# Feed-forward weights in one transfer behind both x chunks, later query and key weights in one, and the casts dealt out anew

### What does this kernel compute?

```python
def ffn(x):                                  # w_*: int32, scale 1/127
    h = silu(x @ wg.T) * (x @ wu.T)          # 128 -> 384
    return h @ wd.T                          # 384 -> 128
def attention(x):                            # 16 heads of 64, causal
    xn = layernorm(x) * ln_gamma + ln_beta
    q, k, v = split(xn @ w_qkv.T, 3)
    return softmax(mask(q * 64 ** -0.5 @ k.T)) @ v @ w_out.T + b_out
x = x + 0.5 * ffn(layernorm(x))              # x: (8, 512, 128) f32
x = x + attention(layernorm(x))
x = x + 0.5 * ffn(layernorm(x))
```

### Which lines change?

Both chunks of x are issued first, then all feed-forward weights (gates, ups, downs: 9 blocks of 128 columns) in one transfer with one semaphore. The query and key weights of pairs 0 and 1 keep a transfer of their own; those of pairs 2 to 7 come in one. The arrays in HBM are laid out to match: a row of the feed-forward weights has 4.5 KB where it had 1.5, a row of the later query and key weights 6 KB where it had 2, and a row of x is 1 KB cut out of a row of 2 KB. GpSimd casts gates and downs back to back, before the second norm's power; the ups are cast by ScalarE after the high part of chunk 0, and no longer by VectorE.

```diff
--- before.py
+++ after.py
@@ -35,11 +35,12 @@
 
 
 def build_program(nc):
-    x_d = nc.dram_tensor("x", [CHUNKS * P, CT], FP32, kind="ExternalInput").ap()
-    wffn_d = nc.dram_tensor("w_ffn", [3 * P, HID], I32, kind="ExternalInput").ap()
+    x_d = nc.dram_tensor("x", [P, QT * P], FP32, kind="ExternalInput").ap()
+    wffn_d = nc.dram_tensor("w_ffn", [P, WJ * P], I32, kind="ExternalInput").ap()
     vec_d = nc.dram_tensor("vectors", [P, 2], FP32, kind="ExternalInput").ap()
     bout_d = nc.dram_tensor("b_out", [P, CT], FP32, kind="ExternalInput").ap()
-    wqk_d = nc.dram_tensor("w_qk", [len(GROUPS) * P, PAIRS * 2 * P // len(GROUPS)], FP32, kind="ExternalInput").ap()
+    wqk_d = [nc.dram_tensor("w_qk0", [P, 4 * P], FP32, kind="ExternalInput").ap(),
+             nc.dram_tensor("w_qk1", [P, (PAIRS * 2 - 4) * P], FP32, kind="ExternalInput").ap()]
     wv_d = nc.dram_tensor("w_v", [HEADS // VGROUP * P, SEQ], FP32, kind="ExternalInput").ap()
     wo_d = nc.dram_tensor("w_o", [P, PAIRS * P], FP32, kind="ExternalInput").ap()
     out_d = nc.dram_tensor("out", [P, QT * P], FP32, kind="ExternalOutput").ap()
@@ -162,8 +163,8 @@
             return bank[HJ + j][:, c * CT:(c + 1) * CT] if f == 0 else b_gu[c][j][:, CT:]
 
         x_loaded = [sem("ld_x0"), sem("ld_x1")]
-        ffn_loaded = [sem("ld_ffn0"), sem("ld_ffn1"), sem("ld_ffn2")]
-        vectors_loaded, qk_loaded = sem("ld_vec"), [sem(f"ld_qk{i}") for i in range(len(GROUPS))]
+        ffn_loaded = sem("ld_ffn")
+        vectors_loaded, first_qk_loaded, other_qk_loaded = sem("ld_vec"), sem("ld_qk0"), sem("ld_qk1")
         v_loaded, o_loaded, bias_loaded = [sem("ld_v0"), sem("ld_v1")], sem("ld_o"), sem("ld_bias")
         ident_ready, mask_ready, constants_ready = sem("ident_ready"), sem("mask_ready"), sem("constants_ready")
         gate_weights_ready, up_weights_ready, down_weights_ready = sem("gate_weights_ready"), sem("up_weights_ready"), sem("down_weights_ready")
@@ -216,28 +217,19 @@
                 return dram[i * P:(i + 1) * P, :]
 
             def load_x(c):
-                sp.dma_start(chunk(xres, c), block_of(x_d, c)).then_inc(x_loaded[c], 16)
-
-            def load_ffn(i):
-                cols = slice(i * HID, (i + 1) * HID)
-                sp.dma_start(wffn_i[:, cols], block_of(wffn_d, i)).then_inc(ffn_loaded[i], 16)
-
-            def load_qk(i):
-                sp.dma_start(wqk[:, group_cols(i)], block_of(wqk_d, i)).then_inc(qk_loaded[i], 16)
+                sp.dma_start(chunk(xres, c), chunk(x_d, c)).then_inc(x_loaded[c], 16)
+
 
             def load_v(g):
                 sp.dma_start(wv[:, value_cols(g)], block_of(wv_d, g)).then_inc(v_loaded[g], 16)
 
             load_x(0)
-            load_ffn(0)
             load_x(1)
-            load_ffn(1)
-            load_ffn(2)
+            sp.dma_start(wffn_i[:, :], wffn_d).then_inc(ffn_loaded, 16)
             sp.dma_start(vec[:, :], vec_d).then_inc(vectors_loaded, 16)
-            load_qk(0)
+            sp.dma_start(wqk[:, 0:4 * P], wqk_d[0]).then_inc(first_qk_loaded, 16)
             load_v(0)
-            for i in range(1, len(GROUPS)):
-                load_qk(i)
+            sp.dma_start(wqk[:, 4 * P:], wqk_d[1]).then_inc(other_qk_loaded, 16)
             sp.dma_start(bout[:, :], bout_d).then_inc(bias_loaded, 16)
             load_v(1)
             sp.dma_start(wo[:, :, :].rearrange("p n d -> p (n d)"), wo_d).then_inc(o_loaded, 16)
@@ -273,24 +265,22 @@
                 weights_rest(group_cols(i))
 
             def qk_weights(i):
-                pool.wait_ge(qk_loaded[i], 16)
+                pool.wait_ge(other_qk_loaded, 16)
                 pool.tensor_copy(wqk_hi[:, group_cols(i)], wqk[:, group_cols(i)]).then_inc(wqk_hi_ready, 1)
                 qk_weights_lo(i)
 
             pool.wait_ge(constants_ready, 1)
             factors(0)
             pool.wait_ge(normed_ready[0], 1)
-            pool.wait_ge(ffn_loaded[0], 16)
+            pool.wait_ge(ffn_loaded, 16)
             pool.tensor_copy(wffn[:, 0:HID], wffn_i[:, 0:HID]).then_inc(gate_weights_ready, 1)
+            pool.tensor_copy(wdown[:, :], wffn_i[:, 2 * HID:]).then_inc(down_weights_ready, 1)
             factors(1)
 
-            pool.wait_ge(normed_ready[0], 2)
-            pool.wait_ge(ffn_loaded[2], 16)
-            pool.tensor_copy(wdown[:, :], wffn_i[:, 2 * HID:]).then_inc(down_weights_ready, 1)
             factors(CHUNKS)
 
             pool.wait_ge(normed_ready[0], CHUNKS + 1)
-            pool.wait_ge(qk_loaded[0], 16)
+            pool.wait_ge(first_qk_loaded, 16)
             pool.tensor_copy(wqk_hi[:, pair_cols(1)], wqk[:, pair_cols(1)]).then_inc(first_wqk_hi_ready, 1)
             pool.wait_ge(first_wqk_hi_ready, 1)
             weights_rest(pair_cols(1))
@@ -352,7 +342,7 @@
                 act.activation(h_f[:, i, :], gate_bank(f, chunk_of(m), j), ACT.Silu, scale=SCALE_INT8).then_inc(silu_ready, 1)
 
             def qk_weights_hi(i):
-                act.wait_ge(qk_loaded[i], 16)
+                act.wait_ge(other_qk_loaded, 16)
                 cols = group_cols(i)
                 act.activation(wqk_hi[:, cols], wqk[:, cols], ACT.Copy).then_inc(wqk_hi_ready, 1)
 
@@ -369,6 +359,8 @@
             scaled_input(0)
             normed(0)
             input_hi(0)
+            act.wait_ge(ffn_loaded, 16)
+            act.activation(wffn[:, HID:2 * HID], wffn_i[:, HID:2 * HID], ACT.Copy).then_inc(up_weights_ready, 1)
             silu(0, 0)
             normed(1)
             silu(0, 1)
@@ -576,8 +568,6 @@
             variances(1, FFN_EPS)
             input_lo(0)
             centred(1)
-            dve.wait_ge(ffn_loaded[1], 16)
-            dve.tensor_copy(wffn[:, HID:2 * HID], wffn_i[:, HID:2 * HID]).then_inc(up_weights_ready, 1)
             normed(1)
             for j in range(HJ):
                 hidden(0, j)
@@ -815,7 +805,7 @@
             def early_products(c):
                 pe.wait_ge(xa_ready, c + 1)
                 if c == 0:
-                    pe.wait_ge(qk_loaded[0], 16)
+                    pe.wait_ge(first_qk_loaded, 16)
                 for i, (into, done, ready) in enumerate(((b_q0, early_q_done, early_q_ready), (b_k0, early_k_done, early_k_ready))):
                     if c == 1:
 
@@ -1061,14 +1051,15 @@
     gate_up = [np.asarray(w).T for w in (L0_ffn_w_gate, L0_ffn_w_up)]
     down = np.asarray(L0_ffn_w_down).reshape(P, HJ, P).transpose(2, 1, 0).reshape(P, HID)
     repeated = {
-        "w_ffn": np.ascontiguousarray(np.concatenate(gate_up + [down], axis=0)),
+        "w_ffn": np.ascontiguousarray(np.concatenate(gate_up + [down], axis=1)),
         "vectors": np.ascontiguousarray(np.stack([np.asarray(v) for v in (L0_attn_ln_gamma, L0_attn_ln_beta)], axis=1)),
         "b_out": np.ascontiguousarray(np.tile(np.asarray(L0_attn_b_out), (P, TC))),
-        "w_qk": np.ascontiguousarray(w_qkv[0:2].transpose(3, 1, 0, 2).reshape(P, len(GROUPS), -1).transpose(1, 0, 2).reshape(len(GROUPS) * P, -1)),
+        "w_qk0": np.ascontiguousarray(w_qkv[0:2, 0:2].transpose(3, 1, 0, 2).reshape(P, -1)),
+        "w_qk1": np.ascontiguousarray(w_qkv[0:2, 2:].transpose(3, 1, 0, 2).reshape(P, -1)),
         "w_v": np.ascontiguousarray(w_qkv[2].transpose(2, 0, 1).reshape(P, HEADS // VGROUP, SEQ).transpose(1, 0, 2).reshape(HEADS // VGROUP * P, SEQ)),
         "w_o": np.ascontiguousarray(np.asarray(L0_attn_w_out).reshape(P, PAIRS, P).transpose(2, 1, 0).reshape(P, PAIRS * P)),
     }
-    in_maps = [{"x": np.ascontiguousarray(x[c].reshape(CHUNKS, TC, P, P).transpose(0, 2, 1, 3).reshape(CHUNKS * P, CT)), **repeated}
+    in_maps = [{"x": np.ascontiguousarray(x[c].reshape(QT, P, P).transpose(1, 0, 2).reshape(P, QT * P)), **repeated}
                for c in range(NCORES)]
     nc = bacc.Bacc("TRN2", target_bir_lowering=False, num_devices=1)
     build_program(nc)
```

### Where does the old version spend its time?

One profiled execution on the slowest core, in us unless ns is written; L12 is line 12 of the kernel. 1 busy time (PEld: TensorE's weight loads), 2 busy tenths in 40 slices (PEclk: granted clock), 3 DMA queues, 4 the chain that ended last, 5 costly groups with the idle time before them and its releaser, 6 DMA issues.

```text
span 100.7 us, 2810 instructions; the slowest of 8 cores (100.4 to 100.7 us)
## 1 busy us (share of the span) xinstructions
PE 96.7 (96%) x1040; PEld 76.1 (76%) x1040; DVE 77.4 (77%) x299; ACT 73.6 (73%) x221; POOL 49.8 (49%) x93
## 2 busy tenths in 40 slices
PE   6989999999999999999999999999999999999990
PEld 2459883544778988898798889869878897877890
DVE  0586867766895799699879979989989989278561
ACT  5236778969998669958976995896697698584430
POOL 5342247247887927952992780394097064422000
PEclk9999999999999999999999999999999999999999
DMA  2779960000000000000000000000000000000003
GB/s 59 152 187 256 310 260 0 3 7 3 0 0 7 0 0 0 7 3 0 0 7 3 0 0 7 0 0 7 3 0 0 7 0 0 0 7 0 0 3 104
DMA packets 2462, 3.52 MB, mean 35 GB/s; under 512 B 400, under 2 KB 1552, under 8 KB 2448
## 3 DMA queue, kind: packets, MB, share of 16 engines
q1 hardware_dynamic: 2448, 3.34, 11.9%
HBM read 3.08 MB, written 0.26 MB: 33 GB/s over the span
## 4 chain that ended last, share of the span: by engine, by line
PE 88%; DMA 4%; DVE 3%; SPq 1%; issue 1%; ACT 0%
PE bank L913 19%; PE bank L846 17%; PE bank L872 12%; PE bank L739 6%; PE bank L940 5%; PE bank L807 5%; PE bank L767 5%; PE bank L741 4%; PE bank L740 4%; DMA xres<-x 4%; PE bank L826 4%; PE bank L928 2%; PE bank L823 2%; PE bank L1051 2%; PE bank L746 1%; PE bank L762 1%
## 5 line engine op out<-in xcount | busy, mean ns | idle before, releaser
L310 POOL TENSOR_SCALAR prob<-prob,rrec 128x128 f32<-128x128 f32 (+2 forms) x64 | 33.2, 532 | 28.6 <-DVE rrec L612 26.8
L403 ACT ACTIVATE prob<-bank,negm 128x128 f32<-128x128 f32 (+2 forms) x64 | 33.3, 538 | 6.2 <-DVE negm L606 6.0
L606 DVE CUSTOM_DVE_ANT_0 bank<-bank,mask 128x128 f32<-128x128 f32 (+2 forms) x64 | 29.6, 516 | 1.4 <-PE bank L846 1.3
L913 PE MATMUL bank<-pt,v 128*64 128x128 f32 (+1 forms) x288 | 19.4, 288 | 0.0
L913 PEld LDWEIGHTS bank<-pt,v 128*64 128x64 f32 x288 | 16.1, 137 | 3.7 <-issue 2.4
L410 ACT ACTIVATE pt<-bank 128x384 f32<-128x384 f32 (+1 forms) x24 | 12.0, 527 | 5.1 <-PE bank L872 5.1
L617 DVE COPY pt<-bank 128x384 f32<-128x384 f32 (+1 forms) x24 | 13.5, 598 | 2.5 <-PE bank L872 2.2
L403 ACT ACTIVATION_READ_ACCUMULATOR prob<-bank,negm 128x1 f32 x64 | 13.9, 216 | 0.0
L872 PEld LDWEIGHTS bank<-ident,prob 64*128 64x128 f32 x320 | 11.1, 139 | 2.6 <-issue 0.9
L872 PE MATMUL bank<-ident,prob 64*128 64x64 f32 x320 | 12.7, 226 | 0.0
L612 DVE RECIPROCAL rrec<-rsum 128x1 f32<-128x1 f32 (+1 forms) x48 | 7.7, 161 | 3.2 <-ACT prob L403 2.7
(11 more groups left out here) (94 smaller groups left out, 172.3 us busy)
## 6 DMA issues: line engine op xcount, KB each, us to landing
wqk<-w_qk SPq DMA_DIRECT2D x4, 256.0 KB, 7.4
wffn_i<-w_ffn SPq DMA_DIRECT2D x3, 192.0 KB, 4.8
wv<-w_v SPq DMA_DIRECT2D x2, 256.0 KB, 7.3
wo<-w_o SPq DMA_DIRECT2D x1, 512.0 KB, 7.8
xres<-x SPq DMA_DIRECT2D x2, 128.0 KB, 3.0
bout<-b_out SPq DMA_DIRECT2D x1, 128.0 KB, 7.1
out<-xres SPq DMA_DIRECT2D x1, 128.0 KB, 2.0
out<-xres SPq DMA_DIRECT2D x2, 64.0 KB, 1.8
```

Of the source, the lines that this page charges most:

```text
L310: last = pool.tensor_scalar(cols, cols, stat(rrec, s, i, h), 1.0, ALU.mult, ALU.mult)
L403: last = act.activation(prob[h][:, s % SLOTS, cols], b_s[s % SLOTS][h][:, cols], ACT.Exp, bias=stat(negm, s, i, h), scale=-1.0, accum_out= ...
L606: last = dve.tensor_tensor_reduce(tile, tile, mask[:, SEQ - P * (q + 1):], scale=-1.0, scalar=-MASKED, op0=ALU.add, op1=ALU.min, accum_out ...
L913: last = pe.matmul(into[half(h), dst], v_sb[:, g, kt, head * DH:(head + 1) * DH], turned.rearrange("p b q -> p (b q)"), start=start and kt ...
```

### How fast was the old version?

| what | value |
|---|---|
| time, median of 3 runs | 102.85 us (102.84 to 105.56) |
| profiled execution: time | 102.51 us |
| profiled execution: span of the slowest core | 100.7 us (cores 100.4 to 100.7) |
| TensorE busy | 96.7 us, 96% of the span |
| VectorE, ScalarE, GpSimd busy | 77.4, 73.6, 49.8 us |
| chain of waits that ended last | TensorE 88%, DMA 4%, VectorE 3% |
| the first x chunk is used from | 2.89 us |
| the second x chunk lands, by the chain | 5.44 us |
| loads to SBUF, from issue to landing (median) | x 3.0, feed-forward 4.8, query and key 7.4 us |

### Faster or slower?

The kernel now needs 3.9% more time.

The changed kernel takes 106.93 us (median of 4 runs, 106.55 to 107.88), against 103.06 us for the kernel before beside it. The ratio is 1.0394, 95% interval 1.032 to 1.0469: 4 us slower. One of the four executions of the kernel before, at 105.56 us, was a slow one and stands outside the ratio. The profiled execution took 106.62 us, and its slowest core is core 5. The shift is complete before the attention starts: the first query product (256 columns, pair 0) started at 14.03 us before and starts at 18.32 us now, 4.29 us later, and the span grew by 4.1 us.

What follows compares the result with a forecast made beforehand. Attention was taken as bound by TensorE, so only the first feed-forward layer's start counted. Gates 0.4 us late, ups starting as now: 0 to 0.2 us lost, against up to 0.4 gained; 102.85 us, range 102.3 to 103.8.

Steps and rivals of the forecast that it cites:

- What bounds the kernel: Whole kernel: only a moved start of the first feed-forward layer counts; the attention, bound by TensorE, keeps its length.
- The landing at 6.05 us: Joined feed-forward transfer: at 302 GB/s or more it lands at 5.45 us, plus 0.6; first gate product 0.4 us later.
- The correction of 0.6 us: Added to the 5.45 us landing, because the same sum gave 7.0 us for the old order where 7.6 was seen.
- the strongest slow way: Feed-forward weights: long rows no faster, landing 7.6 us, shift 1.4 us or more, 104.4 us; over 2% slower: 0.04.
- GpSimd's order: Down cast ahead of second rstd, which ends near 7.8 us, not 7.21; second transposes at 8.3 have just that slack.
- No cost from the query and key weights: Later query and key weights land by about 13.7 us, ahead of first use at 14.95, and cost nothing.

### Why was the prediction wrong?

The prediction was no change, 102.85 us with a range of 102.3 to 103.8. Measured were 106.93 us, 4% slower.

**The main cause.** The gates, needed first, share a semaphore with the ups and the downs, so the first cast waits for all 576 KB. The first gate product started at 8.65 us on the slowest core instead of 6.26, 2.39 us later. TensorE idled 2.30 us meanwhile and its granted clock fell to 0.50. From the first gate product to the first query product (18.32 us) it took 9.67 us where it had taken 14.03 - 6.26 = 7.77, 1.90 us longer. The sum is 4.29 us, and the span grew by 4.1. A core of the same execution that kept its clock needed only 7.26 us, since its products hardly wait for their inputs once all weights are there; so on the slowest core the clock cost 2.4 us, and 0.5 us of it was won back. With the three parts on semaphores of their own behind the same x chunks the kernel took 1.0098 of the time before; with the same three parts and the first casts waiting for all of them, 1.0305 (the joined transfer: 1.0394). These ratios come from different chips, each against the kernel before on its own; the one that shares a chip with the 1.0305 has three semaphores too, and the second rstd ahead of the down cast, and took 1.0035. In each of the four executions of the changed kernel 4 or 5 of the 8 cores show a mean clock of 0.984 or less, in the five of the kernel at 1.0098 none.

**What bounds the kernel: right.** It was said that only a shift of the first feed-forward layer counts and that the attention keeps its length. From the first query product to the end of the span it takes 100.7 - 14.03 = 86.7 us before and 104.8 - 18.32 = 86.5 after.

**The landing at 6.05 us: mis-sized by 1.5 us on the mean, by 1.9 on the slowest core.** It was worked out at 302 GB/s, a rate read between 9 and 12 us for rows of 2 KB, on the argument that longer rows move at least as fast. The weights landed at 6.7 to 8.3 us over the eight cores, mean 7.5; on the slowest core at 7.97. From 3 to 6 us its queues moved 152 GB/s at a share of 0.75, about 200 at full share, which is what they moved with rows of 1 to 1.5 KB before (172 at 0.87, 198). The rate went with the stretch of time and not with the length of the rows; why it is low early stays open. With all later loads held back until the weights had landed, they landed at a mean of 6.9 us, against 7.3 and 7.7 in two kernels on the same chip that didn't hold them: sharing the DMA engines explains 0.3 to 0.7 us, and 0.9 us stay. A small part is the start of the sum: the first x chunk, taken to land at 2.9 us, was in use from 2.91 to 3.42 us, mean 3.22. The correction of 0.6 us, carried over from the old order, was too small by its own rates: 704 KB behind the first x chunk at 198 GB/s end at 6.5 us and not 7.0, where 7.6 was seen, so 1.1 us was due. Even that gives 6.55 us. The rule of the Trainium skill, page "DMA: Bandwidth & Descriptors", section "Rules for kernel authors", is to coalesce many small transfers into one large one. No run here shows a gain from it at these sizes: in three transfers of 192 KB the last landed at 7.1 to 7.9 us.

**The clock: missing.** The sum had TensorE wait and then go on at its old pace. Even the strongest slow way, long rows that move no faster and weights at 7.6 us, was priced at "1.4 us or more" and 104.4 us, the wait alone. The mechanism of that way was the one that happened; the price left out the second half. With nine idle-filling products ahead of the gates the kernel took 1.016 of the time before, although the weights still landed at a mean of 7.3 us. That is 2.4 us less than the 1.0394 of the changed kernel, and 1.9 us less than the 1.0348 of the joined transfer alone, which ran on the same chip: some 2 us of the 4 are clock. The Trainium skill, page "TensorE: Matmul & The Clock Gate", section "HAM oscillation — how this bites in real kernels", tells of products that wait for a transfer and then start at the slower clock; the trace of the slowest core agrees, with 0.50 from 9 to 12 us; two of the eight cores waited too and kept their clock.

**GpSimd's order, up to 0.2 us lost: mis-sized, and hidden.** The down cast now stands ahead of the second rstd, the power that the second norm waits for. In the kernel as changed this drowns in the late landing. With three transfers it comes out: the down cast waited for its own transfer until 7.90 us, the second rstd behind it ended at 9.06 us instead of 7.21, and about 1 us was lost. With the rstd ahead of the cast the ratio went from 1.0098 to 1.0035 (0.9995 to 1.0075), on another chip.

**No cost from the query and key weights: right.** They landed at 13.6 us on the slowest core, where 13.7 was forecast. Their first use on ScalarE waited for nothing, and that holds where nothing is delayed too: at 14.6 us, on a core of the kernel with three semaphores and the rstd first. The kernel with only the joined feed-forward transfer was as slow within the intervals (1.0348, 1.0303 to 1.0394), so the joined query and key transfer and the new casts carry little or nothing of the loss.

### What carries over to other kernels?

Before joining transfers, ask which consumer waits for which bytes: one semaphore makes the first consumer wait for the last byte, and longer rows need not pay for it. Price an idle stretch of TensorE twice, as the wait and as the slow products that may stand behind it, and read the granted clock and the durations of equal products beside the busy share. Take a transfer rate from the same stretch of the run in which the transfer will move, and don't put a small operation that others wait for behind a cast that waits for a load.

### What was not expected of the hardware?

- The length of the idle time did not sort the cores of one execution. In the changed kernel core 0 idled 1.39 us ahead of the gates, with its weights at 6.68 us, and ran its products at half speed; core 7 idled 2.63 us and kept its clock at 1.00 (three gate products in 0.62 us). Why it was spared stays open.
- The record of the granted clock can show 1.00 where the products are slow. Core 6 of the changed kernel has 1.000 for the whole span, but its first three gate products took 1.01 us, as on core 5, and not 0.62 us as on core 7. The idle time ahead of the gates doesn't explain it: the transposes at 5.82 us already took 0.66 us where core 5 needed 0.44. In the kernel before, the first six products of 512 columns took 584 to 631 ns each at a recorded 1.00, and two like them at 91 us took 380. The changed kernel starts the same way. So the record leaves slow products out, and the durations are the safer sign.

```profile
5.82 0.66 PE L736 MATMUL bank<-ident,xn 128*128 128x128 f32 x2
...
8.00 1.01 PE L757 MATMUL bank<-xT_hi,wffn 128*128 128x256 f32 x3 [0.98 <-POOL wffn L276]
```

- With the second x chunk issued right behind the first, the first was late on many cores: in use from 2.76 to 4.00 us over the profiled executions of the seven kernels with this order, mean 3.16, against 2.70 to 2.98 us, mean 2.87, in the one profiled execution of the kernel before. Whether the order causes it was not tried alone.
- The same transfer landed at 6.7 to 8.3 us on the eight cores of one execution, a spread of 1.6 us. The latest landing wasn't on the slowest core, since the clock decided too.
